# A graph network kernel: the scalar engine's copy of one bias column, and the unrolled part of a loop, moved by four steps

### Which function is being tuned?

```python
def reference(x, src, dst, edge_attr_128, edge_weight, W0, u, W1, b1, g1, be1, W2, b2, g2, be2, W3, b3):
    # 3125 nodes, 53125 edges sorted by dst, 128 features
    msgs = x[dst] * edge_weight[:, None]
    x = layernorm(x + segment_sum(msgs, src, 3125) @ W0)
    agg = segment_sum(edge_attr_128, dst, 3125)
    h = concatenate([x, agg, broadcast(u)], axis=1)      # u has 16 elements
    h = layernorm(relu(h @ W1 + b1)) * g1 + be1
    h = layernorm(relu(h @ W2 + b2)) * g2 + be2
    return layernorm(x + h @ W3 + b3)
```

### What does the change do?

ACT copies the bias column at the end of its step 20 and no longer in its step 16; PE still makes it in step 16. Steps 17 to 20 are written out, and the hardware loop makes one turn (steps 21 to 24) and not two. The conditions on `PART_ENDS` leave out its last entry, so that the new written-out steps prepare no part beyond the last.

```diff
--- before.py
+++ after.py
@@ -48,7 +48,7 @@
 RING = 4
 PAIR = 2
 PART_ENDS = [1, 7, 16, TILES]
-FIRST = 17
+FIRST = 21
 QUAD = 32
 QUADS = -(-W // QUAD)
 CHUNKS = 6
@@ -527,12 +527,12 @@
                     keep_turned(g - 2, p)
                 if isinstance(g, int) and g == 0:
                     rows_to_f32(1)
-                if isinstance(g, int) and g + AHEAD + 2 in PART_ENDS[1:]:
+                if isinstance(g, int) and g + AHEAD + 2 in PART_ENDS[1:-1]:
                     rows_to_f32(PART_ENDS.index(g + AHEAD + 2) + 1)
-                if isinstance(g, int) and g == PART_ENDS[-2]:
+                if isinstance(g, int) and g == FIRST - 1:
                     act.wait_ge(s["bias_mm"], 1)
                     nc.scalar.activation(bias[0][:, 0:1], bias_ps, ACT.Copy).then_inc(s["bias"], 1)
-                if isinstance(g, int) and g + 1 in PART_ENDS:
+                if isinstance(g, int) and g + 1 in PART_ENDS[:-1]:
 
                     act.wait_ge(s["setup"], n_setup * (PART_ENDS.index(g + 1) + 2))
 
@@ -868,7 +868,7 @@
                 TT(values[p].rearrange("p j (f b c) -> p (j f) b c", f=FIELDS, c=2),
                    in_set[p][:].unsqueeze(2).to_broadcast([P, J, FIELDS, B]),
                    edge_fields.unsqueeze(2).to_broadcast(by_field), ALU.mult).then_inc(s["values"], 1)
-                if isinstance(g, int) and g + AHEAD in PART_ENDS[1:]:
+                if isinstance(g, int) and g + AHEAD in PART_ENDS[1:-1]:
                     prepare(PART_ENDS.index(g + AHEAD) + 1)
                 if not first:
                     set_one_hot(g + AHEAD, p)
@@ -1229,7 +1229,7 @@
                     i = MM(rec_ps[p][:, 0:FIELDS * B], at_rank[p][:, j // 2, :, j % 2], values[p][:, j, :],
                            start=(j == 0), stop=(j == J - 1))
                 i.then_inc(s["rec_mm"], 1)
-                if isinstance(g, int) and g + AHEAD + 1 in PART_ENDS[1:]:
+                if isinstance(g, int) and g + AHEAD + 1 in PART_ENDS[1:-1]:
                     turn_rows_in(PART_ENDS.index(g + AHEAD + 1) + 1)
 
                 pe.wait_ge(s["at_node"], g + 1)
```

### What does the profiler show before the change?

One profiled execution on the slowest core, in us unless ns is written; L12 is line 12 of the kernel. 1 busy time (PEld: TensorE's weight loads), 2 busy tenths in 40 slices (PEclk: granted clock), 3 DMA queues, 4 the chain that ended last, 5 costly groups with the idle time before them and its releaser, 6 DMA issues.

```text
span 446.0 us, 14881 instructions
## 1 busy us (share of the span) xinstructions
PE 410.7 (92%) x5508; PEld 368.3 (83%) x5508; DVE 378.3 (85%) x731; ACT 309.2 (69%) x934; POOL 24.0 (5%) x70
## 2 busy tenths in 40 slices
PE   3769897897979999899999999999999999999995
PEld 2538676786758779899999999999999999999973
DVE  2798999899969999999889888988889888889345
ACT  1476968998499973566766676677777676766652
POOL 5454000000010000000000000000000000000000
PEclk9988989998989999999999999999999999999998
DMA  5374489988948500000000000000000000000000
GB/s 131 97 261 122 119 242 268 323 203 244 366 131 249 177 0 4 2 1 1 9 7 7 7 7 7 7 6 9 6 7 11 10 7 7 9 6 7 8 8 23
DMA packets 31573, 34.74 MB, mean 78 GB/s; under 512 B 4852, under 2 KB 31516, under 8 KB 31516
## 3 DMA queue, kind: packets, MB, share of 16 engines
q1 hardware_dynamic: 28284, 33.63, 24.8%
q10 hardware_dynamic: 2400, 0.06, 0.3%
q0 software_dynamic: 832, 0.24, 0.3%
HBM read 32.33 MB, written 1.60 MB: 76 GB/s over the span
## 4 chain that ended last, share of the span: by engine, by line
PE 67%; SPq 10%; DVE 8%; issue 5%; DMA 4%; ACT 4%; ACTq 0%; DVEq 0%
PE bank L1317 33%; PE bank L1307 16%; PE bank L1243 4%; SPq L316 4%; SPq L318 3%; DMA arena<-in_edge_attr 3%; ACT arena L517 3%; PE bank L1361 2%; PE bank L1326 2%; DVE arena L877 1%; SPq L416 1%; PE bank L1229 1%; PE bank L1338 1%; DVE arena L868 1%; PE bank L1356 1%
## 5 line engine op out<-in xcount | busy, mean ns | idle before, releaser
L1317 PE MATMUL bank<-arena,x_sb 125*128 125x125 f32 x1250 | 160.9, 279 | 0.8 <-ACT arena L585 0.8
L1317 PEld LDWEIGHTS bank<-arena,x_sb 125*128 125x128 f32 x1250 | 147.3, 192 | 3.7 <-ACT arena L585 0.9
L585 ACT ACTIVATE arena<-bank 125x500 f32<-125x500 f32 (+1 forms) x175 | 93.9, 546 | 67.7 <-PE bank L1307 36.8
L922 DVE TENSOR_TENSOR arena<-arena,records 128x3328 f16<-128x3328 f16 (+1 forms) x54 | 94.7, 1758 | 0.1
L1307 PE MATMUL bank<-arena 128*128 128x125 f16 x1300 | 83.8, 218 | 1.4 <-DVE arena L922 0.7
L1307 PEld LDWEIGHTS bank<-arena 128*128 128x128 f16 x1300 | 78.1, 98 | 2.5 <-issue 1.8
L517 ACT ACTIVATE arena<-number,lo_now 128x96 f32<-128x96 f32 (+2 forms) x300 | 76.4, 341 | 0.8
L1243 PE MATMUL bank<-arena 128*32 128x128 f32 x1800 | 61.0, 293 | 6.0 <-ACT agg L557 3.1
L1243 PEld LDWEIGHTS bank<-arena 128*32 128x32 f32 x1800 | 53.0, 118 | 9.5 <-issue 7.2
L917 DVE TENSOR_TENSOR arena<-records,node_no 128x3328 f16<-128x3328 f16 (+1 forms) x27 | 47.6, 1762 | 4.3 <-issue 3.4
L913 DVE TENSOR_TENSOR arena<-records,node_no 128x3328 f16<-128x3328 f16 (+1 forms) x27 | 47.4, 1755 | 0.4 <-ACT records L548 0.4
(11 more groups left out here) (166 smaller groups left out, 480.7 us busy)
## 6 DMA issues: line engine op xcount, KB each, us to landing
arena<-in_edge_attr SPq DMA_DIRECT2D x25, 1152.0 KB, 8.3
x_sb<-in_x SPq DMA_DIRECT2D x5, 312.5 KB
out<-result SPq DMA_DIRECT2D x25, 62.5 KB
src_rows<-in_src SPq DMA_DIRECT2D x24, 9.0 KB
w_rows<-in_edge_weight POOLq DMA_DIRECT2D x20, 9.0 KB, 3.5
dst_rows<-in_dst SPq DMA_DIRECT2D x18, 9.0 KB
dst_all<-in_dst SPq DMA_DIRECT2D x1, 207.5 KB
w_sb<-in_L_gnn_W SPq DMA_DIRECT2D x2, 64.0 KB
```

What stands on the lines that cost most here:

```text
L585: nc.scalar.activation(adj[k][:, 0:n], adj_ps[k][0:W, 0:n], ACT.Copy).then_inc(s["adj"], 1)
L922: TT(by_pairs(weighted[p][k], at), by_pairs(src1h, at), from_records(b, 2 + k, at), ALU.mult) \
L1317: i = MM(agg0_ps[p][:, 0:W], x_sb[:, slot, :], adj[ORDER[p][q]][:, c * W:(c + 1) * W], start=(slot == 0), stop=(slot == TILES - 1))
```

### How long did it take before?

| | before |
|---|---|
| time, median of 3 runs | 447.56 us (446.35 to 449.38) |
| the profiled execution's time | 447.65 us |
| its span | 446.0 us |
| PE busy | 410.7 us (92%) |
| DVE busy | 378.3 us (85%) |
| ACT busy | 309.2 us (69%) |
| POOL busy | 24.0 us (5%) |
| granted PE clock, mean of the span | 0.978 |

### What did the forecast say?

Without ACT's wait, DVE was taken to bound the first half at 4.76 us a step: 4.4 us earlier, counted as 4.2 us after small pauses, the second half only sliding forward. Forecast 443.4 us, range 441.8 to 446.5.

### Did it help?

Run time went down by 1.5%.

| | before | after |
|---|---|---|
| time, median of 4 runs each | 448.06 us (446.35 to 449.38) | 441.19 us (440.72 to 442.54) |
| the profiled execution's time | 447.65 us | 441.33 us |
| its span | 446.0 us | 439.7 us |
| DVE busy, ACT busy | 378.3, 309.2 us | 378.4, 309.4 us |
| instructions | 14,881 | 14,757 |

The ratio is 0.985 (95% interval 0.981 to 0.990), a gain of 6.5 us by the ratio. The same kernel measured again on the chip of the experiments gave 0.987 (0.984 to 0.990), 5.8 us. The forecast also held a gain within 1% for likelier (0.54) than a larger one (0.42), and both measurements show the larger one.

What follows compares the result with a forecast made beforehand.

Steps and rivals of the forecast that it cites:

- a gain within 1%: Whole kernel: time changes by less than the 1% line (4.5 us), chance 0.54, against 0.42 for faster by over 1%.
- the wait and who waits for whom: First half, step 16: ACT idles 5.09 us for PE's product; PE then waits for ACT, DVE 3.91 us for PE.
- DVE would be the next limit: First half from step 17: DVE, at 4.76 us a step, ends the half 4.4 us earlier, at 156.5 us.
- ACT's 5 us or so: First half: ACT, at 4.85 us a step, ends some 5 us earlier and does not take back DVE's gain.
- DVE's pace, 4.76 us for a step: Steps 17 to 24: DVE takes 4.76 us a step when nothing holds it, read from 118.38 to 123.14.
- few tenths of small pauses: DVE in the first half: probably keeps a few tenths of us of pauses, so 4.2 us counted, not 4.4.
- the written-out steps ran at the loop's pace: Steps 17 to 20: writing out four steps changes no arithmetic, and earlier written-out steps ran as fast as looped ones.
- the 4.2 forecast: First half: gain of 4.2 us, with the second half bound by PE and only sliding forward.
- The feared costs: Steps 17 to 24: instruction stops or dearer loop entry, some 6 us, kernel about 449 us; slower had chance 0.04.
- A side remark of the forecast: First half: POOL's split of the bias comes 15 to 20 us later, still well ahead of its use.

### Why was the prediction right in its mechanism and wrong in its size?

**The main cause of the measured gain is the wait that the copy made.** ACT works in order. In the kernel before it stood for 5.09 us in step 16, until PE had made a product behind its own step 16, and so started step 17 that much late; PE then waited 3.1 us for ACT and DVE 3.91 us for PE. With the copy moved alone and the loop kept, the stretch from DVE's one-hot of step 16 to the second half fell from 50.41 to 46.35 us, and the time by a ratio of 0.993. With the steps written out alone, ACT still waited 5.0 us, and the time did not change (ratio 1.000). This was forecast, the wait and who waits for whom.

**That DVE would be the next limit, and would cap the gain below ACT's 5 us or so, was right.** After the change DVE does its steps 17 to 24 without a pause, and ACT is the one that waits (0.80 us). The others are close behind. PE takes 4.57 us for a step where nothing holds it (L1204 starts at 127.03 and at 131.60), DVE 4.65, and ACT 4.87. ACT is the slowest and stays off the limit only by its lead: its L557 ends 2.2 us before PE's L1243 starts in step 17 (122.53 and 124.76), and 0.2 us before it in step 24:

```profile
156.50 0.29 ACT L557 ACTIVATE agg<-bank 128x125 f32<-128x125 f32 x1
157.02 2.17 PE L1243 MATMUL bank<-arena 128*32 128x128 f32 x72
```

**The step that failed is DVE's pace, 4.76 us for a step, and the "few tenths of small pauses" on top of it.** The forecast took 4.76 us from the distance between steps 16 and 17 of the kernel before, as if it were the pace of written-out code, and kept it. But DVE's part of step 17 was already in the hardware loop there. In the written-out steps of that same trace the pace is 4.65 to 4.66 us where nothing waits, as from step 3 to step 4:

```profile
46.56 1.35 DVE L877 TENSOR_TENSOR arena<-rank_all,rank_no 128x2304 f16<-128x2304 f16 x1
```

(step 3 starts at 41.90). The sentence that the written-out steps ran at the loop's pace was therefore false, and could have been refuted before the change was timed. Eight steps at 0.10 us and the 0.2 us that the forecast took off for pauses make 1.0 us of the 1.2 us by which the gain ahead of the second half, 5.4 us, passed the 4.2 forecast. The difference shows when one line is asked for, the set-membership one-hot L829, from 124 to 160 us: its operations with their durations and times, before and then after.

```profile
L829 DVEq FUSED_REGOPS  x6: 57/57/57, 127.5 to 155.7; - x6
L829 DVE TENSOR_TENSOR in_set<-bucket,bucket_no x6: 402/402/403, 127.9 to 155.9; 128x468 f16<-128x468 f16 x6
```

```profile
L829 DVE TENSOR_TENSOR in_set<-bucket,bucket_no x7: 403/403/404, 126.4 to 154.4; 128x468 f16<-128x468 f16 x7
```

In the loop DVE's queue (DVEq) runs a register operation ahead of L829, whose address depends on the loop's counter, and the start of L829 stands 1.26 us behind that of L868 and not 1.16 us; in step 18 it is 1.61 us. Over seven steps that is 1.2 us: 33.79 us with the loop kept, 32.58 us after the change. With DVE's steps alone written out the seven steps took 32.80 us, and the kernel had a ratio of 0.990, between 0.993 and 0.987. So DVE's own loop is shown to be the cause of its longer steps. That the 0.10 us is the register operation is a reading of the rows, and they say how. There are such operations ahead of L863, L868 and L882 too, and those starts do not move. In step 17 of the kernel before, the one of L868 runs 0.5 us before L868 starts (121.56), while DVE is still busy. The one of L829 runs only when L868 has ended (121.56 + 1.12 = 122.68), since in the loop the wait for L868's result stands on it, and L829 follows at 122.82:

```profile
L868 DVEq FUSED_REGOPS  x1: 57/57/57, 121.0 to 121.0; - x1
L829 DVEq FUSED_REGOPS  x1: 57/57/57, 122.7 to 122.7; - x1
```

What holds the extra 0.36 us of step 18 was not isolated.

**The one turn that was left costs DVE nothing that shows.** A hardware loop still makes the steps 21 to 24. In the changed kernel DVE sets a counter ahead of it and counts and branches once at its end, and PE and ACT do the same:

```profile
L288 DVEq MOVE  x1: 44/44/44, 135.8 to 135.8; - x1
L288 DVEq ALU_OP  x1: 52/52/52, 154.4 to 154.4; - x1
L288 DVEq COMPARE_BRANCH  x1: 55/55/55, 154.5 to 154.5; - x1
```

But the register operations ahead of DVE's instructions, 40 of them in the two turns of the kernel before, are gone (the program has 14,757 instructions for 14,881). So all of DVE's steps 17 to 24 got the shorter pace, and not four of them, and the step over the loop's entry took 4.66 us (136.06 to 140.72). The feared costs, of stops for instructions and of entering the loop near the end of the half, did not appear.

**The sum, corrected:** from one-hot 16 to the second half, 4.1 us from the wait and 1.3 us from DVE's straight code behind it (46.35 - 45.04), 5.4 us in all, against 4.2 forecast. The second is worth less without the first: with the steps written out and the copy left in step 16 this stretch fell by 0.8 us only (50.41 to 49.57), for there ACT's pace sets most of it. The 1.3 us holds in three profiles with the copy moved and DVE's steps written out (45.04, 45.09 and 45.31 us) against two with the loop kept (46.35 and 46.44). In a second profile of the changed kernel the stretch took 46.47 us, because edge features landed late and PE stood 2.15 us in step 15; the seven steps of DVE behind it took 32.90 us. The other 0.9 us of the 6.3 between the two profiles is from ahead of step 16, where the programs are the same and the profiles scatter by as much; nothing ties it to the change. With 5.4 us the time comes to 442.2 us from the 447.56 us of the table, within the range. So the mis-sized pace explains 1.2 us of the 2.2 us by which the forecast missed; the last microsecond, which put the time outside the range, is of the size of that scatter and no run ties it to the change. The measured 441.19 us lies below the corrected sum, and the second measurement of the same kernel (5.8 us) is nearer to 5.4 us than the first.

**Moving by four steps was more than needed.** With the copy one step later and the same straight code, the kernel had the changed one's time (441.6 us); PE starts the product 0.42 us before ACT asks for it. The room is thin, though.

**A side remark of the forecast was a little off.** POOL's split of the bias was to come 15 to 20 us later. It came 13.6 us later (137.44 for 123.80), still some 20 us ahead of its use by PE at 159.84, so it cost nothing.

**What stays open:** the timed difference between the changed kernel and the one with only the copy moved is 2.5 us (441.53 and 443.99 us), and the profiles' stretch up to the second half explains 1.3 us of it; both profiles of the latter also have 1.4 to 1.5 us more at the very end of the kernel, from PE's clock (below), which would explain the rest. Whether the kernel's form makes that more frequent was not settled.

### What carries over to other kernels?

In a pipeline of in-order engines, put a one-off step where its input is already made, at the consumer's place in the order and not the producer's; here one step of the loop later was enough to give back the wait. Then ask which engine is next, and take its pace from the code it will run: a step inside a hardware loop and the same step written out can differ (4.76 and 4.65 us), and only on the engine that limits does this count. Before you forecast from two lines of a timeline, see on which side of the loop's start each of them lies, and in the code that is left, which instructions still need register operations and whether these have to wait.

### What did the runs show of the hardware?

**DVE's steps are longer in the loop, and of its register operations only one moves a start.** In the loop five of them stand in each step of DVE, of 57 to 65 ns each. From the start of L863 to that of L868 it is 0.53 us with them and without, and from L868 to L829 it is 1.26 us with them and 1.16 without. Besides this 0.10 us in every step, the loop's second step was 0.36 us longer in its first turn (step 18) and 0.11 us in its second (step 22), for which the runs show no cause. ACT's eight steps took 38.75 us in the loop and the same written out, with the copy in step 16 in both.

**The end of the kernel comes in two lengths.** From the first multiplication of the second half to the end it is 277.1 to 277.3 us in five profiles and 278.6 to 278.7 us in three: in both with the copy moved alone and in the one with the steps written out alone. The granted clock of TensorE makes the difference. Read by half microseconds from 22 to 4 us ahead of the end, the clock is 0.50 for some 3 us in each of the three, and in none of the five. Four microseconds of the longer kind (the copy moved alone, where PE had just waited 0.76 and 0.31 us), with busy time and count of each engine, then granted clock, DMA share and GB/s:

```profile
428.00:432.00 4.00, 4.00 (x18) 2.71 (x18) 1.95 (x10) 1.45 (x5) 0.00 (x0) 0.61 0.06 16
```

and the same work, shifted, in the kernel before:

```profile
434.00:438.00 4.00, 3.62 (x24) 2.49 (x23) 2.48 (x13) 2.21 (x9) 0.00 (x0) 1.00 0.06 16
```

A clock of 0.61 is a mix of the two levels, 1.2 and 2.4 GHz. The ten matrix multiplications of L1153 (L1154 before) take 2.34 us in it, and 1.26 us at the full clock. The pauses of PE before it are equally long in both kernels, so the same program part can meet a low clock or not. The Trainium skill, on the page "TensorE: Matmul & The Clock Gate", Part 1, says that the array runs at 1.2 GHz in its idle or cold state and at 2.4 GHz in its busy one. The trace agrees on the two levels, 0.50 and 1.00 of full speed; but here the clock fell at 428.9 us, while PE was busy, a little over a microsecond behind a pause of 0.31 us.

**Behind the stall of PE in step 17 the clock was low too.** In the kernel before, behind the 3.11 us wait for ACT, the multiplications of that step took 3.57 us, at a granted clock of 0.59 from 128.8 to 132.5 us, where it had been 1.00 from 124 to 128.8; after the change they took 2.17 us. With the steps written out and the copy left in step 16 they took 3.10 us behind a wait of 2.90.

```profile
128.88 3.57 PE L1243 MATMUL bank<-arena 128*32 128x128 f32 x72 [3.11 <-ACT agg L557]
```

```profile
124.76 2.17 PE L1243 MATMUL bank<-arena 128*32 128x128 f32 x72
```

ACT was not held by it: it went on at 4.86 us a step, and so this second loss was hidden behind the first.
